# One-hots, gates, x split and x1 statistics of a two-layer graph network moved between engines and buffers

## The chip, the cores and the metric

The kernel runs on one core of a Trainium2 chip. The metric is the device time of one execution in microseconds. Engines are named as in the profile: PE is TensorE's matmul side and PEld its weight loads, DVE is VectorE, ACT is ScalarE, POOL is GpSimd, SP is SyncE (which here only issues DMAs).

## The reference, cut to what matters

Two graph layers over 6250 nodes of 256 features and 206250 edges that are sorted by `dst`, each layer followed by a residual and a layer norm:

```python
# layer 0
e   = relu(edge_attr @ ee_w1 + ee_b1) @ ee_w2 + ee_b2
agg = segment_sum(x[src] + e, dst)
h   = relu(ln(((1 + eps) * x + agg) @ w1 + b1)); h = relu(ln(h @ w2 + b2))
x1  = layernorm(x + relu(ln(x + h @ w3 + b3)))
# layer 1
h     = (x1 - mean(x1, axis=0)) * rsqrt(var(x1, axis=0) + eps) * gamma + beta
a_in  = segment_sum((h @ W_in + b_in)[src] * iw[:, None], dst)
a_out = segment_sum((h @ W_out + b_out)[dst] * ow[:, None], src)
xi    = concat(a_in, a_out) @ W_x2i + b_x2i;  hh = h @ W_h2h
gate  = sigmoid(xi_i + hh_i);  new = tanh(xi_n + hh_n)
out   = layernorm(x1 + new + gate * (h - new))
```

## The kernel before, in words

Nodes are kept in 49 blocks of 128 (`NB`), edges in 1620 tiles of 128 (`TILES`), 30 tiles to a chunk (`CT`), 54 chunks (`NCH`). The sums of a layer lie in `acc`, 128 partitions by 49 blocks by 512 numbers. Nothing schedules the code: each engine has a block of its own, its instructions run in the order in which they are written, and engines wait for one another on counted semaphores (`wait_ge`, `then_inc`). The stages follow one another, each a block that ends when all of its engines have ended.

1. `prepare` turns the edge lists into fields of a sort, and x into the table `x_plus_b2` in DRAM from which the first layer gathers. For seven groups of seven blocks: POOL adds b2 (line 277), DVE forms (1+eps)x + (x+b2) (line 392), ACT copies x+b2 rounded to fp32r into `high` (line 301), DVE subtracts that to get the low part (line 397), and SP stores both (lines 255 and 256). At the end ACT fills the right half of `acc` with relu(b1) (line 306).
2. `sum_edges` works in pairs of tiles, 15 pairs to a chunk, 5 to a third of a chunk. POOL gathers the rows of both tiles with one indirect DMA each (line 544) into `terms`, a ring of five pairs (`RING`), so that a gather waits until PE has summed the pair five before. It also needs the third's `index`, which SP loads once PE has finished the third two before. PE computes the hidden layer of the edges two pairs ahead (lines 565, 567), ACT applies the relu and rounds (line 652), DVE makes the low part (`low_parts`, line 727), and PE sums with the one-hots of the tile (line 582). Those come from DVE once per third: `one_hots` copies ten columns of `near` to PSUM (line 736) and compares them with the row 0..127 `iota` (line 738). They are stored to DRAM for the second layer. In the same loop DVE sorts the chunk into records: a scan (line 752), ranks (759, 765), slots and fields (774, 777) in steps 6 to 11 of a chunk.
3. `node_network` runs the three dense layers for each of the 49 blocks; the result x1 is put into both halves of `acc`.
4. `make_tables` computes the mean and variance of x1 over the nodes on DVE (96 `bn_stats` in a loop, line 1358), then h, and stores the tables `feat_in` and `feat_out`.
5. `sum_features` has six bodies of 54 groups of five tiles, and a short last part. For a group POOL gathers five tiles (line 1518) into a ring of three groups (`RING2`), ACT scales and rounds (line 1618), DVE makes the low part (line 1668), PE sums both with the stored one-hots (line 1568). In the same group PE builds two matrices from the records (line 1535: `left` by `right`) and applies them to a window of `feat_out` (line 1545). DVE makes `left` by comparing `iota` with a slice of `rec_at` (line 1678), both in SBUF, and `right` with four `tensor_scalar` (line 1681).
6. `gates`: for each block PE turns the sums and h (lines 1915, 1917) into `ps_t`, a ring of `TURNS` = 3, and multiplies into `ps_g` with 12 matmuls of 512 columns (lines 1928, 1930, 1934). DVE adds the bias (line 1979), ACT takes sigmoid and tanh (1962, 1963), DVE mixes (`mix`, lines 1984 to 1991) with four operations of which the first reads `ps_t`. PE's `turn(b)` waits for it:

```python
if b >= TURNS:
    pe.wait_ge(mixed, b - TURNS + 1)
```

PE's order is turn(b+1), multiply(b). DVE's is add_bias(b+1), mix(b).

Of the kernel before, what the change touches and what calls it, by code (L numbers as in the profile page):

```python
# [5 lines left out]
P = 128  # L6
ALU = mybir.AluOpType
# [10 lines left out]
C = 256  # L18
# [62 lines left out]
def gnn_kernel(nc, a, out):  # L81

    with ExitStack() as whole:
        def scratch(name, shape, dt):
# [29 lines left out]
            "far_ones": sb("far_ones", [P, 1]),  # L114
            "rank": sb("rank_sb", [P, TILES], BF16),
# [70 lines left out]
def prepare(nc, a, dram, t):  # L186
# [4 lines left out]
    with ExitStack() as s:  # L191
# [26 lines left out]
        loaded, x_loaded = n.sem("loaded"), n.sem("x_loaded")  # L218
# [14 lines left out]
        def _(sp):  # L233
# [6 lines left out]
            sp.dma_start(acc[:, :, 0:C], a["x"].rearrange("(b p) c -> p b c", p=P)).then_inc(x_loaded, 16)  # L240
# [10 lines left out]
            table = dram["x_plus_b2"].rearrange("(b p) c -> p b c", p=P)  # L251
            for q in range(QS):
                blocks = slice(q * SEED, (q + 1) * SEED)
                sp.wait_ge(low_ready, q + 1)
                sp.dma_start(table[:, blocks, 0:C], high[:, q % 2]).then_inc(xb_stored[q % 2], 16)
                sp.dma_start(table[:, blocks, C:2 * C], acc[:, blocks, C:2 * C]).then_inc(xb_stored[q % 2], 16)
# [3 lines left out]
        def _(pool):  # L260
# [12 lines left out]
            pool.wait_ge(loaded, 96)  # L273
            pool.wait_ge(x_loaded, 16)
            for q in range(QS):
                blocks = slice(q * SEED, (q + 1) * SEED)
                nc.gpsimd.tensor_tensor(acc[:, blocks, C:2 * C], acc[:, blocks, 0:C],
                                        b2[:].unsqueeze(1).to_broadcast([P, SEED, C]), ALU.add).then_inc(xb_ready, 1)
# [14 lines left out]
        @block.scalar  # L293
        def _(act):
            act.wait_ge(loaded, 96)
            for q in range(QS):
                blocks = slice(q * SEED, (q + 1) * SEED)
                act.wait_ge(acc_ready, q + 1)
# [4 lines left out]
            for k in range(2):  # L303
                act.wait_ge(xb_stored[k], (QS + 1 - k) // 2 * 32)
            for q in range(QS):
                nc.scalar.activation(acc[:, q * SEED:(q + 1) * SEED, C:2 * C],
                                     b1[:].unsqueeze(1).to_broadcast([P, SEED, C]), ACT.Relu)

        @block.vector
        def _(v):  # L310
# [14 lines left out]
            v.tensor_reduce(chunk_min[:], chunks(near), AX, ALU.min).then_inc(min_ready, 1)  # L325
            v.tensor_tensor(loop[:], srcf[:], near, ALU.is_equal)
# [60 lines left out]
            v.wait_ge(x_loaded, 16)  # L387
            then(v.tensor_scalar(eps[:], eps[:], 1.0, None, ALU.add))
            v.wait_ge(xb_ready, QS)
            for q in range(QS):  # L390
                blocks = slice(q * SEED, (q + 1) * SEED)
                v.scalar_tensor_tensor(out=acc[:, blocks, 0:C], in0=acc[:, blocks, 0:C], scalar=eps[:, 0:1],
                                       in1=acc[:, blocks, C:2 * C], op0=ALU.mult, op1=ALU.add).then_inc(acc_ready, 1)
            for q in range(QS):
                blocks = slice(q * SEED, (q + 1) * SEED)
                v.wait_ge(high_ready, q + 1)
                v.tensor_tensor(acc[:, blocks, C:2 * C].bitcast(F32R), acc[:, blocks, C:2 * C], high[:, q % 2], ALU.subtract
                                ).then_inc(low_ready, 1)


def sum_edges(nc, a, dram, t):
# [4 lines left out]
    with nc.cleanup_on_exit(), ExitStack() as s:  # L406
# [9 lines left out]
        hot = n.sb("hot", [P, 2, THIRD, P], F32R)  # L416
        terms = n.sb("terms", [P, RING, 2, 2, 2, C])
# [21 lines left out]
        put_near = ps_put[:, SORT_W:SORT_W + 2 * THIRD].rearrange("p (k t) -> p k t", k=2)  # L439
        put_rank = ps_put[:, SORT_W + 2 * THIRD:SORT_W + 2 * THIRD + CT]  # L440
# [9 lines left out]
        sort_put, near_put = n.sem("sort_put"), n.sem("near_put")  # L450
# [192 lines left out]
        def _(act):  # L643
# [10 lines left out]

            def turn_hots(c):
# [21 lines left out]
            def body(i, first=False):  # L677
                for u in range(BODY):
# [8 lines left out]
                    relu(i, u)  # L687

            bodies_of(act, body)
# [5 lines left out]
        def _(v):  # L695
# [3 lines left out]
            v.sem_inc(sort_used, 1)  # L699
            v.memset(again[:], 1.0).then_inc(turns_v, 1)  # L700
# [29 lines left out]

            def one_hots(i, q):
                third = i * 6 + q
                if not isinstance(third, int) or third >= 2:
                    v.wait_ge(summed, (third - 1) * RING)
                    v.wait_ge(hot_stored[q % 2], (i * 3 + q // 2) * 16)
# [1322 lines left out]
```

## Time and profile before

| | us |
|---|---|
| three runs | 6873.01, 6885.29, 6888.67 (median 6885.29) |
| profiled execution, its time | 6888.08 |
| its span | 6886.3 |
| PE busy in the span | 5864.0 (85%) |
| DVE busy | 4913.4 (71%) |
| POOL busy | 3446.3 (50%) |
| ACT busy | 2263.9 (33%) |

The profiled execution took 1.8 us more than its span and 2.8 us more than the median of the runs. Shares over the whole span say little, since the six stages follow one another with different limits: POOL works in stages 2 and 5 only. Each stage is read by itself: its stretch in a table of stretches, then who waits for whom in it, then single blocks, groups or chunks in the timeline. Times of instructions on PE overlap (a matmul's row lasts longer than the distance to the next one), so paces are read from starts.

### The profile page before, as it was taken

How to read it: one execution, taken by the hardware profiler on the slowest of the kernel's cores; microseconds unless marked ns; L12 is line 12 of the kernel's file. 1: busy time of each engine (PE TensorE's matmuls, PEld its weight loads, DVE VectorE, ACT ScalarE, POOL GpSimd, SP SyncE). 2: the span in 40 equal slices, each digit the busy share in tenths (PEclk: the TensorE clock that was granted, in tenths of full speed). 3: DMA queues.
4: the chain of work that ended last, by engine and by line, in shares of the span. 5: the costliest groups of instructions: out<-in, count | busy, mean ns of one | idle time of the engine just before them, and what ended most of it. 6: DMA issues, size and time to landing. Idle time of an engine off the chain costs nothing. (4 is left out here: it accounts for less than half of the span.)

```text
span 6886.3 us, 107612 instructions
## 1 busy us (share of the span) xinstructions
PE 5864.0 (85%) x27431; PEld 3523.9 (51%) x27431; DVE 4913.4 (71%) x9899; ACT 2263.9 (33%) x4792; POOL 3446.3 (50%) x3259
## 2 busy tenths in 40 slices
PE   0888888888888879999999689999999999998676
PEld 0444444444444445555555356666666666666332
DVE  6889999999899954444444677777777878776233
ACT  1222222332222223333333044444444444443111
POOL 1777777777777720000000077777777777774000
PEclk9999999999999989999999799999999999999888
DMA  4888888888888840000000556565656656555111
GB/s 164 251 255 256 258 259 258 255 256 257 257 253 261 259 134 5 5 5 5 5 5 5 181 178 182 174 184 175 181 167 184 186 172 186 166 177 137 53 42 33
DMA packets 625564, 1106.48 MB, mean 161 GB/s; under 512 B 129763, under 2 KB 403366, under 8 KB 624934
## 3 DMA queue, kind: packets, MB, share of 16 engines
q0 software_dynamic: 207360, 637.22, 31.5%
q1 hardware_dynamic: 364118, 352.52, 16.1%
q10 hardware_dynamic: 53712, 112.61, 5.0%
q8 instruction: 129, 2.11, 0.1%
q14 instruction: 245, 2.01, 0.1%
HBM read 942.97 MB, written 159.03 MB: 160 GB/s over the span
## 5 line engine op out<-in xcount | busy, mean ns | idle before, releaser
L1518 POOL DMA_INDIRECT sum_rows<-feat_in,sum_index x1620 | 1763.8, 1089 | 2062.2 <-DMA sum_index<-in_src 1504.7
L544 POOL DMA_INDIRECT sum_terms<-x_plus_b,sum_index x1620 | 1653.3, 1021 | 648.7 <-issue 443.1
L1545 PE MATMUL sum_ps_out<-sum_part,sum_near 128*128 128x512 f32 (+1 forms) x2808 | 1266.5, 574 | 54.9 <-ACT sum_part L1626 41.4
L582 PE MATMUL sum_ps<-sum_terms,sum_hot 128*128 128x512 f32 x3240 | 1000.2, 431 | 281.2 <-DMA sum_terms<-x_plus_b,sum_index 213.7
L1668 DVE SCALAR_TENSOR_TENSOR sum_rows<-sum_rows,sum_iw,sum_high 128x256 fp32r<-128x256 f32 x1620 | 672.8, 480 | 466.0 <-ACT sum_high L1618 465.1
L1618 ACT ACTIVATE sum_high<-sum_rows,sum_iw 128x256 fp32r<-128x256 f32 x1620 | 681.9, 496 | 895.2 <-DMA sum_rows<-feat_in,sum_index 854.4
L652 ACT ACTIVATE sum_terms<-sum_ps_h 128x512 fp32r<-128x512 f32 x812 | 485.6, 598 | 1435.2 <-PE sum_ps_h L567 1433.3
L582 PEld LDWEIGHTS sum_ps<-sum_terms,sum_hot 128*128 128x128 f32 x3240 | 569.9, 193 | 597.8 <-issue 262.5
L1535 PEld LDWEIGHTS sum_ps_part<-sum_right,sum_left 128*128 128x128 f32 x5292 | 681.0, 194 | 258.0 <-issue 149.2
L1535 PE MATMUL sum_ps_part<-sum_right,sum_left 128*128 128x128 f32 x5292 | 726.5, 280 | 86.0 <-DVE sum_right L1681 84.9
L1681 DVE TENSOR_SCALAR sum_right<-iota,sum_record 128x128 f32<-128x128 f32 x2646 | 756.1, 366 | 0.0
L727 DVE SCALAR_TENSOR_TENSOR sum_terms<-sum_ps_h,sum_terms 128x512 fp32r<-128x512 f32 x812 | 556.4, 687 | 213.5 <-ACT sum_terms L652 199.4
L1037 PE MATMUL net_ps_z<-net_w,net_act_t 128*128 128x512 f32 x1568 | 687.5, 597 | 0.2 <-ACT net_act_t L1115 0.2
L1545 PEld LDWEIGHTS sum_ps_out<-sum_part,sum_near 128*128 128x128 f32 x2808 | 473.9, 192 | 391.7 <-issue 313.3
L1626 ACT ACTIVATE sum_part<-sum_ps_part 128x512 f32<-128x512 f32 (+1 forms) x702 | 390.5, 563 | 495.2 <-PE sum_ps_part L1535 490.8
L1568 PE MATMUL sum_ps<-sum_high,sum_hot 128*128 128x256 f32 x1620 | 496.6, 341 | 9.1 <-DVE sum_rows L1668 9.1
L567 PE MATMUL sum_ps_h<-sum_w,sum_attr 64*128 64x256 f32 x3248 | 500.9, 388 | 0.0
L1678 DVE TENSOR_TENSOR sum_left<-iota,rec_at_sb 128x512 f32<-128x512 f32 (+1 forms) x702 | 458.8, 653 | 33.2 <-PE sum_ps_part L1535 29.0
L1037 PEld LDWEIGHTS net_ps_z<-net_w,net_act_t 128*128 128x128 f32 x1568 | 294.9, 191 | 358.8 <-issue 317.7
L777 DVE TENSOR_TENSOR sum_fields<-sum_oh_t,sum_ps_put 128x1250 bf16<-128x1250 bf16 x324 | 470.2, 1451 | 0.0
L1194 DVE TENSOR_TENSOR net_z<-net_ps_z,net_bias 128x512 f32<-128x512 f32 x196 | 135.6, 692 | 399.6 <-PE net_ps_z L1037 393.4
L1568 PE MATMUL sum_ps<-sum_rows,sum_hot 128*128 128x256 f32 x1620 | 404.4, 284 | 0.0
(226 smaller groups left out, 6777.1 us busy)
## 6 DMA issues: line engine op xcount, KB each, us to landing
hot<-sum_hot SPq DMA_DIRECT2D x162, 640.0 KB
sum_hot<-hot ACTq DMA_DIRECT2D x324, 320.0 KB
sum_near<-feat_out SPq DMA_DIRECT2D x702, 128.0 KB, 2.7
sum_attr<-in_edge_attr SPq DMA_DIRECT2D x324, 160.0 KB, 4.9
sum_terms<-x_plus_b,sum_index POOLq DMA_INDIRECT x1620, 3.7
sum_rows<-feat_in,sum_index POOLq DMA_INDIRECT x1620
acc<-in_x SPq DMA_DIRECT2D x1, 6272.0 KB, 26.8
x_plus_b<-prep_high SPq DMA_DIRECT2D x7, 896.0 KB, 4.4
```

What stands on the lines that cost most here:

```text
L544: pool.indirect_dma_start(out=terms[:, r, j, 0, :, :].rearrange("p h c -> p (h c)"), out_offset=None, in_=dram["x_plus_b2"], in_offset=bas ...
L567: mm = nc.tensor.matmul(ps_h[:, u % 2, j, 0:C], attr[rows, k, at, :], w1[rows, :], start=False, stop=True)
L582: mm = nc.tensor.matmul(ps[:], hot[:, (u // RING) % 2, 2 * (u % RING) + j, :], terms[:, r, j, :, half, :].bitcast(F32R), start=v + j + hal ...
L727: v.scalar_tensor_tensor(out=terms[:, u % RING, :, 1, 1, :].bitcast(F32R), in0=ps_h[:, u % 2, :, 0:C], scalar=0.0, in1=terms[:, u % RING, ...
L1037: mm = nc.tensor.matmul(ps_z[:, m, :], x, w[:, c, m * 512:(m + 1) * 512], start=c == 0, stop=c == len(chunks) - 1)
L1518: pool.indirect_dma_start(out=rows[:, r, j, :], out_offset=None, in_=dram["feat_in"], in_offset=bass.IndirectOffsetOnAxis(ap=index[:, g // ...
L1535: mm = nc.tensor.matmul(ps_part[:, c % 2, b, :], left[:, c % 2, b, :], right[:, c % 2, b, :], start=b == 0, stop=b == size - 1, skip_group ...
L1545: mm = nc.tensor.matmul(ps_out[:, k, 0:size, :].rearrange("p j n -> p (j n)"), near[:, c % WIN, k * P:(k + 1) * P], part[:, c % 2, 0:size, ...
L1568: mm = nc.tensor.matmul(ps[:, (g // CHUNK_GROUPS) % 2, 0:C], hot[:, r, j, :].bitcast(F32R), rhs, start=at + j + half == 0, stop=at == CHUN ...
L1618: ins = nc.scalar.activation(high[:, r, j, :], rows[:, r, j, :], ACT.Copy, scale=iw[:, bass.ds(q * GT + j, 1)])
L1668: ins = v.scalar_tensor_tensor(out=rows[:, r, j, :].bitcast(F32R), in0=rows[:, r, j, :], scalar=iw[:, bass.ds(q * GT + j, 1)], in1=high[:, ...
L1681: ins = v.tensor_scalar(right[:, c % 2, b, :], iota[:], record[:, 0, c, b:b + 1], record[:, 1, c, b:b + 1], ALU.is_equal, ALU.mult)
```

## The change

It touches five stages.

- `prepare`: x comes in seven DMAs on ACT's queue in place of one on SP's. DVE does the addition of b2 in place of POOL, group by group, before the work on the sort. SP stores the table ahead of the sort's arrays, and ACT's fill of a group with relu(b1) follows as soon as its store has landed.
- `sum_edges`: the one-hots are made by ACT in two steps. `distances` writes |near - iota| for each tile (ten ACTIVATEs of 128 columns to a third, spread as 3, 3, 2 and 2 behind the relu of four pairs), and one ACTIVATE of 1280 columns turns them to relu(1 - distance). DVE's two instructions are gone.
- `node_network`: DVE takes the statistics of block b-1 of x1 at the end of its body for block b (two `bn_stats`). `make_tables` has only those of the last block.
- `sum_features`: `iota` is copied to a PSUM bank once, and `left` is compared with that copy.
- `gates`: the ring `ps_t` has 5 places in place of 3.

```diff
@@ prepare, sync
-            sp.dma_start(acc[:, :, 0:C], a["x"].rearrange("(b p) c -> p b c", p=P)).then_inc(x_loaded, 16)
+            table = dram["x_plus_b2"].rearrange("(b p) c -> p b c", p=P)
+            for q in range(QS):
+                blocks = slice(q * SEED, (q + 1) * SEED)
+                sp.wait_ge(low_ready, q + 1)
+                sp.dma_start(table[:, blocks, 0:C], high[:, q % 2]).then_inc(xb_stored[q % 2], 16)
+                sp.dma_start(table[:, blocks, C:2 * C], acc[:, blocks, C:2 * C]).then_inc(xb_stored[q % 2], 16)
             sp.wait_ge(base_ready, 1)
@@ prepare, gpsimd
-                nc.gpsimd.tensor_tensor(acc[:, blocks, C:2 * C], acc[:, blocks, 0:C],
-                                        b2[:].unsqueeze(1).to_broadcast([P, SEED, C]), ALU.add).then_inc(xb_ready, 1)
@@ prepare, scalar
+                act.dma_start(acc[:, blocks, 0:C], a["x"].rearrange("(b p) c -> p b c", p=P)[:, blocks, :]
+                              ).then_inc(x_loaded[q], 16)
...
+            for q in range(QS):
+                blocks = slice(q * SEED, (q + 1) * SEED)
                 if q >= 2:
-                    act.wait_ge(xb_stored[q % 2], q // 2 * 32)
+                    hidden_of_none(q - 2)
+                act.wait_ge(xb_ready, q + 1)
@@ prepare, vector
+            for q in range(QS):
+                blocks = slice(q * SEED, (q + 1) * SEED)
+                v.wait_ge(x_loaded[q], 16)
+                v.tensor_tensor(acc[:, blocks, C:2 * C], acc[:, blocks, 0:C],
+                                b2[:].unsqueeze(1).to_broadcast([P, SEED, C]), ALU.add).then_inc(xb_ready, 1)
+                if q:
+                    low_parts(q - 1)
+                v.wait_ge(xb_ready, q + 1)
+                v.scalar_tensor_tensor(out=acc[:, blocks, 0:C], in0=acc[:, blocks, 0:C], scalar=eps[:, 0:1],
+                                       in1=acc[:, blocks, C:2 * C], op0=ALU.mult, op1=ALU.add).then_inc(acc_ready, 1)
+            low_parts(QS - 1)
@@ sum_edges, scalar
+            def distances(i, q, tiles):
...
+                for t_ in tiles:
+                    ins = nc.scalar.activation(gaps[:, t_, :], iota[:], ACT.Abs, scale=-1.0,
+                                               bias=near[:, bass.ds(third * THIRD + t_, 1)])
...
+            def one_hots(i, q):
...
+                    act.wait_ge(summed, (third - 1) * RING)
+                    act.wait_ge(hot_stored[q % 2], (i * 3 + q // 2) * 16)
+                act.wait_ge(gaps_ready, third + 1)
+                nc.scalar.activation(hot[:, q % 2], gaps[:], ACT.Relu, scale=-1.0, bias=one[:, 0:1]
+                                     ).then_inc(hot_ready, 1)
...
                     relu(i, u)
-
+                    q, at = u // RING + 1, u % RING
+                    if at < 4:
+                        distances(i, q, range(at * 3 - at // 3, min(at * 3 + 3 - at // 2, THIRD)))
+                    if at == 3:
+                        one_hots(i, q)
@@ sum_edges, vector
-                v.tensor_copy(put_near[:, q % 2], near[:, bass.ds(third * THIRD, THIRD)]).then_inc(near_put, 1)
-                v.wait_ge(near_put, third + 1)
-                v.tensor_tensor(hot[:, q % 2], iota[:].unsqueeze(1).to_broadcast([P, THIRD, P]),
-                                put_near[:, q % 2].unsqueeze(2).to_broadcast([P, THIRD, P]),
-                                ALU.is_equal).then_inc(hot_ready, 1)
@@ node_network, vector
+            def node_stats(b):
+                v.wait_ge(x1_stored, b + 2)
+                for c in range(CC):
+                    v.bn_stats(t["stats"][:, c, bass.ds(b, 1), :].rearrange("p b s -> p (b s)"),
+                               acc[:, bass.ds(b, 1), C + c * P:C + (c + 1) * P].rearrange("p b c -> p (b c)"))
...
                 output(b, last)
+                if not isinstance(b, int) or b:
+                    node_stats(b - 1)
@@ make_tables, vector
-            with v.Fori(0, NB // 6) as i:
-                for k in range(6):
-                    b = i * 6 + k
-                    for c in range(CC):
-                        v.bn_stats(stats[:, c, bass.ds(b, 1), :].rearrange("p b s -> p (b s)"),
@@ sum_features, vector
+            v.tensor_copy(put_iota[:, 0:P], iota[:]).then_inc(iota_put, 1)
+            v.wait_ge(iota_put, 1)
...
-                v.tensor_tensor(left[:, c % 2, 0:size, :], iota[:].unsqueeze(1).to_broadcast([P, size, P]), slot_dst,
+                v.tensor_tensor(left[:, c % 2, 0:size, :], put_iota[:, 0:P].unsqueeze(1).to_broadcast([P, size, P]), slot_dst,
                                 ALU.is_equal)
@@ gates
-    LOADS, TURNS = SEED, 3
+    LOADS, TURNS = SEED, 5
```

DVE in `prepare`, from the end of the loads on, before the change:

```order
L325 TENSOR_REDUCE prep_chunk_min<-near_first 128x54
L326 TENSOR_TENSOR prep_loop<-prep_srcf,near_first 128x1620
L327 TENSOR_SCALAR prep_tmp<-prep_srci 128x1620
L328 COPY prep_dsti<-near_first 128x1620
L329 CAST prep_sort<-prep_tmp 128x54x30
```

and now:

```order
L326 TENSOR_REDUCE prep_chunk_min<-near_first 128x54
L327 TENSOR_SCALAR prep_eps<-prep_eps 128x1
L339 TENSOR_TENSOR acc<-acc,prep_b 128x7x256
L344 SCALAR_TENSOR_TENSOR acc<-acc,prep_eps 128x7x256
L339 TENSOR_TENSOR acc<-acc,prep_b 128x7x256
L333 TENSOR_TENSOR acc<-acc,prep_high 128x7x256
L344 SCALAR_TENSOR_TENSOR acc<-acc,prep_eps 128x7x256
```

The split of x (three instructions to each of seven groups) stands ahead of the work on the sort, and holds the addition that POOL did.

ACT in `sum_edges`, the first pairs of the first chunk, before (`sum_terms` is the relu of a pair, `sum_oh_t` belongs to the sort):

```order
L652 ACTIVATE sum_terms<-sum_ps_h 128x2x256 x5
L658 ACTIVATE sum_oh_t<-sum_oh 128x1500
L652 ACTIVATE sum_terms<-sum_ps_h 128x2x256 x9
L665 ACTIVATE sum_rec_at<-sum_ps_rec 128x2x50
L667 ACTIVATE sum_ow<-sum_ps_rec 128x150
```

and now:

```order
L661 ACTIVATE sum_terms<-sum_ps_h 128x2x256
L670 ACTIVATE sum_gaps<-iota,near_first 128x128 x3
L661 ACTIVATE sum_terms<-sum_ps_h 128x2x256
L670 ACTIVATE sum_gaps<-iota,near_first 128x128 x3
L661 ACTIVATE sum_terms<-sum_ps_h 128x2x256
L670 ACTIVATE sum_gaps<-iota,near_first 128x128 x2
L661 ACTIVATE sum_terms<-sum_ps_h 128x2x256
L670 ACTIVATE sum_gaps<-iota,near_first 128x128 x2
L681 ACTIVATE sum_hot<-sum_gaps,sum_one 128x1280
L661 ACTIVATE sum_terms<-sum_ps_h 128x2x256
L687 ACTIVATE sum_oh_t<-sum_oh 128x1500
```

Between the relus of a third stand ten distances and the one-hots of the next third.

DVE in `sum_edges`, steps 7 and 8 of the first chunk (`sum_slot` and `sum_fields` belong to the sort), before:

```order
L774 TENSOR_TENSOR sum_slot<-sum_iota_b,sum_ps_put 128x640
L777 TENSOR_TENSOR sum_fields<-sum_oh_t,sum_ps_put 128x1250
L727 SCALAR_TENSOR_TENSOR sum_terms<-sum_ps_h,sum_terms 128x2x256
L736 COPY sum_ps_put<-near_first 128x10
L738 TENSOR_TENSOR sum_hot<-iota,sum_ps_put 128x1280
L774 TENSOR_TENSOR sum_slot<-sum_iota_b,sum_ps_put 128x640
```

and now:

```order
L801 TENSOR_TENSOR sum_slot<-sum_iota_b,sum_ps_put 128x640
L804 TENSOR_TENSOR sum_fields<-sum_oh_t,sum_ps_put 128x1250
L765 SCALAR_TENSOR_TENSOR sum_terms<-sum_ps_h,sum_terms 128x2x256
L801 TENSOR_TENSOR sum_slot<-sum_iota_b,sum_ps_put 128x640
L804 TENSOR_TENSOR sum_fields<-sum_oh_t,sum_ps_put 128x1250
```

The copy and the comparison no longer stand between the low part and the slots. In `sum_features` and `gates` no instruction changes its place.

## Rows read from the trace of the kernel before

**Rows 1.** Stages 2, 5, 6: length; PE, PEld, DVE, ACT, POOL busy (count); clock; DMA.
```profile
162.00:2482.00 2320.00, 1895.59 (x10272) 1023.65 (x10272) 2087.22 (x2558) 680.30 (x1029) 1653.77 (x1622) 0.97 0.83 254
3968.00:6385.00 2417.00, 2265.05 (x11752) 1587.14 (x11752) 1829.69 (x5223) 1075.96 (x2402) 1763.80 (x1620) 0.98 0.59 174
6385.00:6886.00 501.00, 356.26 (x784) 156.23 (x784) 160.45 (x400) 74.10 (x168) 0.00 (x0) 0.83 0.14 42
```

**Rows 2.** Waits 6400 to 6870: engine, line, releaser: us, times, longest.
```profile
PE gates_ps_t L1915 <- DVEq L1988: 121.5, 46, 2.6
```

**Rows 3.** Timeline of the gates: start, us, engine, line, [idle before].
```profile
6403.38 0.38 PE L1915 MATMUL gates_ps_t<-ident,acc 128*128 128x128 f32 x2
...
6411.77 0.41 PE L1915 MATMUL gates_ps_t<-ident,acc 128*128 128x128 f32 x2 [2.64 <-DVEq L1988]
...
6872.60 0.69 DVE L1979 TENSOR_TENSOR gates_pre<-gates_ps_g,gates_bias 128x512 f32<-128x512 f32 x1 [1.85 <-PE gates_ps_g L1934]
```

**Rows 4.** Line 1928 in the gates: min/median/max ns of a matmul.
```profile
L1928 PE MATMUL gates_ps_g<-gates_w_h,gates_h_t x193: 592/1057/1066, 6399.1 to 6868.5; 128*128 128x512 f32 x193
```

**Rows 5.** Waits of POOL in the edge sums, 160 to 2490.
```profile
POOL sum_terms L544 <- DMA sum_index<-in_src: 126.7, 55, 6.1
...
POOL sum_terms L544 <- PE sum_ps L582: 78.9, 128, 4.4
```

**Rows 6.** Timeline of the edge sums: a scan and the gather beside it.
```profile
1541.36 3.27 DVE L752 TENSOR_TENSOR_SCAN sum_upto<-sum_again,sum_oh 128x1500 bf16<-128x1500 bf16 x1
...
1541.75 3.64 POOL L544 DMA_INDIRECT sum_terms<-x_plus_b,sum_index  x1 [0.30 <-issue]
```

**Rows 7.** Groups of lines: the one-hots on DVE, busy us and mean ns.
```profile
L738 DVE TENSOR_TENSOR sum_hot<-iota,sum_ps_put 128x1280 fp32r<-128x1280 f32 x163 | 242.5, 1488 | 5.6
```

**Rows 8.** Timeline of ACT: five scalings of 256 columns; five fills of 1792.
```profile
5003.36 2.11 ACT L1618 ACTIVATE sum_high<-sum_rows,sum_iw 128x256 fp32r<-128x256 f32 x5 [2.67 <-DMA sum_rows<-feat_in,sum_index]
...
153.70 8.02 ACT L306 ACTIVATE acc<-prep_b 128x1792 f32<-128x1792 f32 x5
```

**Rows 9.** Gathers of the feature sums, 4375 to 4745: count, busy us, mean ns.
```profile
L1518 POOL DMA_INDIRECT sum_rows<-feat_in,sum_index x267 | 288.8, 1081 | 93.7 <-issue 76.2 <-PE sum_ps L1568 17.5
```

**Rows 10.** Timeline there: the first and the last stretched gather beside a left.
```profile
4378.97 0.69 DVE L1678 TENSOR_TENSOR sum_left<-iota,rec_at_sb 128x512 f32<-128x512 f32 x1
4379.46 1.00 POOL L1518 DMA_INDIRECT sum_rows<-feat_in,sum_index  x1 [0.30 <-issue]
...
4731.65 0.69 DVE L1678 TENSOR_TENSOR sum_left<-iota,rec_at_sb 128x512 f32<-128x512 f32 x1
4731.83 1.34 POOL L1518 DMA_INDIRECT sum_rows<-feat_in,sum_index  x1 [0.30 <-issue]
```

**Rows 11.** Timeline of PE: starts of four groups of the second body.
```profile
4372.19 0.58 PE L1568 MATMUL sum_ps<-sum_high,sum_hot 128*128 128x256 f32 x1
...
4399.18 0.68 PE L1568 MATMUL sum_ps<-sum_high,sum_hot 128*128 128x256 f32 x1
...
4405.59 0.68 PE L1568 MATMUL sum_ps<-sum_high,sum_hot 128*128 128x256 f32 x1
...
4738.05 0.68 PE L1568 MATMUL sum_ps<-sum_high,sum_hot 128*128 128x256 f32 x1
```

**Rows 12.** Statistics of x1 in the tables: ns of one, first and last start.
```profile
L1358 DVE BATCH_NORM_STATS2 tab_stats<-acc x96: 274/285/295, 3828.0 to 3850.9; - x96
```

**Rows 13.** Timeline of the network: DVE's wait behind the last output of a body.
```profile
2611.73 0.69 DVE L1194 TENSOR_TENSOR net_z<-net_ps_z,net_bias 128x512 f32<-128x512 f32 x1 [6.07 <-PE net_ps_z L1037]
```

**Rows 14.** Timeline of prepare: DVE's start, POOL's additions beside DVE, the first pass on x.
```profile
12.37 1.00 DVE L323 CAST prep_srcf<-prep_srci 128x1620 f32<-128x1620 int32 x1 [11.28 <-DMA prep_eps<-in_eps]
...
30.78 27.44 POOL L277 TENSOR_TENSOR acc<-acc,prep_b 128x1792 f32<-128x1792 f32 x7 [28.94 <-DMA acc<-in_x]
...
34.82 3.88 DVE L347 TENSOR_SCALAR prep_base_i<-prep_base_i 128x54 int32<-128x54 int32 x1
...
95.02 2.08 DVE L392 SCALAR_TENSOR_TENSOR acc<-acc,prep_eps 128x1792 f32<-128x1792 f32 x1
```

More of the change, by code:

```diff
@@ L216, in prepare @@
         ps_far = n.ps("ps_far", [P, 512])
-        loaded, x_loaded = n.sem("loaded"), n.sem("x_loaded")
+        loaded, x_loaded = n.sem("loaded"), [n.sem(f"x_loaded{q}") for q in range(NB // SEED)]
         ident0, pool_done, ones_set = n.sem("ident0"), n.sem("pool_done"), n.sem("ones_set")
@@ L325, in _, with low_parts @@
             v.tensor_reduce(chunk_min[:], chunks(near), AX, ALU.min).then_inc(min_ready, 1)
+            then(v.tensor_scalar(eps[:], eps[:], 1.0, None, ALU.add))
+            def low_parts(q):
+                blocks = slice(q * SEED, (q + 1) * SEED)
+                v.wait_ge(high_ready, q + 1)
+                v.wait_ge(acc_ready, q + 1)
+                v.tensor_tensor(acc[:, blocks, C:2 * C].bitcast(F32R), acc[:, blocks, C:2 * C], high[:, q % 2], ALU.subtract
+                                ).then_inc(low_ready, 1)
+            for q in range(QS):
+                blocks = slice(q * SEED, (q + 1) * SEED)
+                v.wait_ge(x_loaded[q], 16)
[7 more added lines that the diff above has]
+            low_parts(QS - 1)
             v.tensor_tensor(loop[:], srcf[:], near, ALU.is_equal)
@@ L385, in _ @@
             v.tensor_copy(t["far_count"][:, 1:2], total[:])
[L387 to L398, printed above, removed]
 def sum_edges(nc, a, dram, t):
@@ L416, in sum_edges @@
         hot = n.sb("hot", [P, 2, THIRD, P], F32R)
+        gaps = n.sb("gaps", [P, THIRD, P])
+        one = n.sb("one", [P, 1])
         terms = n.sb("terms", [P, RING, 2, 2, 2, C])
@@ L653, in relu @@
                                      ).then_inc(high_ready, 1)
+            def distances(i, q, tiles):
+                third = i * 6 + q
+                if 0 in tiles and (not isinstance(third, int) or third):
+                    act.wait_ge(hot_ready, third)
+                for t_ in tiles:
+                    ins = nc.scalar.activation(gaps[:, t_, :], iota[:], ACT.Abs, scale=-1.0,
+                                               bias=near[:, bass.ds(third * THIRD + t_, 1)])
+                if THIRD - 1 in tiles:
+                    ins.then_inc(gaps_ready, 1)
+            def one_hots(i, q):
+                third = i * 6 + q
+                if not isinstance(third, int) or third >= 2:
+                    act.wait_ge(summed, (third - 1) * RING)
[3 more added lines that the diff above has]
+                                     ).then_inc(hot_ready, 1)
             def turn_hots(c):
@@ L687, in body @@
                     relu(i, u)
+                    q, at = u // RING + 1, u % RING
[3 more added lines that the diff above has]
+                        one_hots(i, q)
+            act.wait_ge(ones_set, 1)
+            distances(0, 0, range(THIRD))
+            one_hots(0, 0)
             bodies_of(act, body)
@@ L699, in _ @@
             v.sem_inc(sort_used, 1)
+            v.memset(one[:], 1.0)
             v.memset(again[:], 1.0).then_inc(turns_v, 1)
@@ L1245, in make_tables @@
         B = 4
-        assert NB % B == 1 and NB % 6 == 1
+        assert NB % B == 1
         h_t = n.sb("h_t", [P, B, CC, P])
```

50 lines of the change are left out of this document (15 added, 35 removed).

## The prediction, made before the changed kernel had run

> **What bounds the kernel now.** I read the stages one by one: first the table of stretches, then who waits for whom, then the timeline of one block, chunk or group. In the table [rows 1] the edge sums take 2320 us with DVE at 90%, PE at 82% and DMA at 83%, the feature sums 2417 us with PE at 94%, and the gates 501 us with PE at 71% and a granted clock of 0.83. No engine fills a stage, so the pace has to be found in the waits.
>
> In the gates PE waits 121.5 us in 46 blocks for DVE's semaphore behind the addition of line 1987 [rows 2]. The reader should see the loop in it: turn(b+1) needs mix(b-2), and DVE does mix(b-2) only behind add_bias(b-1), which needs PE's last product. So PE stands 2.64 us in each block while DVE adds the bias and mixes. The wait costs twice: the first products behind it run at the lower level. Line 1928's matmuls show 592 ns at the least and 1057 ns in the median [rows 4], and PE did nothing for 2.64 us before they start; 1057 ns is the 1.2 GHz level, 592 ns the 2.4 GHz level.
>
> In both sums the pace is POOL's. A free gather takes 0.95 us and 0.30 us pass before the next one [rows 6, 9], so 1.25 us each. In the edge sums 30 gathers make 37.5 us of a chunk of 2320/54 = 43.0 us. The rest is a scan that stretches one gather per chunk by 2.7 us at most [rows 6], about 2.25 us in the mean of 54, and waits for the index and for PE [rows 5]: without their 0.30 us, (126.7 - 55 x 0.3) + (78.9 - 128 x 0.3) = 150.7 us, 2.8 us per chunk. 37.5 + 2.25 + 2.8 = 42.55 explains the chunk. In the feature sums 267 gathers of one body have a mean of 1081 ns where a free one takes 948 [rows 9]: five with their 0.30 us make 6.90 us, and PE's groups, started at 4372.19 and, 53 later, at 4738.05, come every 6.90 us [rows 11]. While PE still has a lead it needs 6.41 us for a group (4399.18 to 4405.59). PE, 94% busy over the stage [rows 1], follows POOL.
>
> **The change part by part.** *Gates.* With five places turn(b+1) needs mix(b-4), two blocks older, and the 2.64 us go. What is late next? DVE has 160/49 = 3.3 us of work per block and ACT 1.5 us [rows 1], DMA is at 14%, so PE itself. A block at the upper clock without the wait ran from 6403.38 to 6411.77 - 2.64, 5.75 us [rows 3], of which the last matmul's drain overlaps the next turn: I take 5.6 us. The 48 blocks from 6403.38 to 6872.60 took 469.2 us, 9.78 each. They become 48 x 5.6 = 268.8 us: **-200 us**. Ends: at 5.75 us -193; at 5.5 us -205. The clock is part of this: at the lower level line 1928's four matmuls would take up to 4 x (1057 - 592) ns = 1.9 us more per block, but PE has no idle left ahead of them, and in the feature sums, where PE is as busy, the clock is 0.98 [rows 1].
>
> *Edge sums.* DVE loses per third 1.49 us [rows 7] and a small copy, 0.16 us: 5 us per chunk of 38.7 us. Nothing is gained by DVE being shorter as such. But the index wait falls on the first third of a chunk: SP loads that index when PE has finished the third two before, and PE is held in steps 5 to 10, where DVE has no idle and one of the three comparisons. That one, 1.6 us, comes straight off a wait of some 2.1 us; the one in step 3 comes off partly. I take 2.0 us of the 2.8 per chunk, 54 x 2.0 = **-108 us**; ends 0.8 (half of one comparison) and 2.8 us, -43 and -150. The scan's 2.25 us stay. ACT takes the work: five scalings of 256 columns come in 2.11 us, 0.42 us each, and five fills of 1792 in 8.02 us, 1.60 us each [rows 8]; the slope is 0.77 ns per column, so a distance of 128 costs 0.32 us and the one-hots of 1280 cost 1.21 us. 30 x 0.32 + 3 x 1.21 = 13.2 us on top of 680/54 = 12.6: 26 us of a chunk of 41. Behind ACT's new waits stand only relus. A relu is held by at most 2 x 0.32 + 1.21 = 1.9 us, and PE works two pairs (5 us) ahead. The waits of the one-hots (`summed`, `hot_stored`) are those that DVE had at the same pair. I put ACT's cost at nothing; the cover is these 15 idle us per chunk.
>
> *Feature sums.* A comparison with `iota` in SBUF reads two operands from there. The gather at 4731.83 began inside one (4731.65 to 4732.34) and lasted 1.34 us [rows 10]; free ones last 0.95. Of the 267, 79 are stretched so, the first by 0.05 and the last by 0.39 us, 26.8 us in all, 0.50 us per group. Gathers beside a comparison or a product with one operand in PSUM (line 738 in the edge sums among them) are not stretched. Without it POOL needs 6.90 - 0.50 = 6.40 us per group. Now PE is late next: 6.41 us, plus two moves in six groups and the own rows in each 27, about 0.22 us in the mean: 6.63. The saving is 0.27 x 53 groups x 6 bodies = **-86 us**. Ends: -25 (low_parts, with both operands in SBUF, now meets more gathers, and PE and POOL at nearly the same pace wait for each other in turn) and -115 (PE near 6.5). The comparison itself gets no shorter, 0.69 us by rows 10; one ahead of the loop copies `iota`, 0.2 us.
>
> The Trainium skill speaks against this term. Its page "SBUF — State Buffer", section "Who interferes with whom", says that a `tensor_tensor` takes only the read side of the port pair that DVE and GpSimd share and did not hold up a DMA issued by GpSimd, since making descriptors needs the write side (which the page calls inferred). By that the term would be 0. Rows 10 say otherwise.
>
> *Tables.* 96 statistics from 3828.0 to 3850.9 + 0.3 [rows 12] stand alone on DVE's way to the first h: **-23 us**. *Network.* Two of them, 2 x 0.285 = 0.57 us per block, come in behind the output. DVE next adds a bias to the first half of a product and then waits 6.07 us for the second half [rows 13]: cost 0, and at most 49 x 0.57 = 28 us if that cover were gone.
>
> *Prepare.* During POOL's seven additions, 27.4 us, small DVE steps of 54 columns each last as long as one of them, 3.88 us [rows 14]; free ones take 0.2 to 0.3. That returns 7 x 3.6 = 25 us. DVE's way from 12.4 to 95.0 was 82.6 us; now it is 82.6 - 25 + 21 passes of 2.08 us (43.7) + seams (2) = 103 us. The start comes later, as x (6.3 MB) now shares the DMA with the first loads: 8 us, so 20 + 103 = 123, and the store of the sort's 2.4 MB ends at about 136 in place of 153.70 + 8.02 = 161.7 [rows 8], since stores and fills run beside DVE: **-25 us**, ends -10 and -33.
>
> **Sum.** 200 + 108 + 86 + 23 + 25 = 442 us against the profiled execution: 6888 - 442 = 6446; the median lay 3 us below it, so **6443 us**.
>
> **The rivals.** A: left does not free the gathers, or PE was the bound: 6443 + 86 = 6529 us. For it: PE is 94% busy in the stage. The Trainium skill's page on SBUF, named above, speaks for it too. Against it: both engines show the 6.90 us, and rows 10 the stretch. Chance 0.11. B: the edge sums gain nothing, since the index stays as late, or ACT delivers relus later and DVE only waits: 6443 + 108 = 6551. For it: DMA at 83%. Chance 0.12. C: in the gates another wait takes the place of the one removed, for instance SP's: the load of block 7q+14 stands in its queue behind the store that waits for `normalise`. At half the gain 6443 + 100 = 6543. Against it: the load then still has three blocks, 17 us. Chance 0.07. Two of A, B, C at once, 6620 to 6660: 0.04. D: slower. ACT becomes the bound of the edge sums. The other stages give 334 us, 6.2 us per chunk, so ACT would have to fill 43.0 + 6.2 = 49.2 us: from (49.2 - 12.6 - 3.6)/30 = 1.1 us per distance on. At the 1.60 us of a fill a chunk takes 64.2 us and the kernel 6888 + 54 x 21.2 - 334 = 7699. Against it: 256 columns take 0.42 us, and the program loads ACT's table once ahead of the loop. Chance 0.015. The Trainium skill, "ScalarE: Activation LUTs", "Rules for kernel authors", would leave relu and its like on VectorE, up to about 3 times faster; by the rows it is 1.65 us against 4.4 us per third, and it only counts if ACT has no room. E: a part does not do what it says: the rings or the copy change nothing, within 0.2%: 0.01.
>
> **How the numbers follow.** The forecast has 0.63; a little over 0.01 is for more than 530 us. Its own range by the ends is 6360 to 6550; the likelier part with A, B and C gives 6375 to 6556, which leaves out the pairs of rivals, D and E. Faster by over 0.2% (14 us, about what a measurement of this kernel tells from none): 0.97, same 0.01, slower 0.02.
>
> **What would show it.** Gates: no wait of line 1915's turns for DVE's semaphore, all of the 1057 ns matmuls near 592, blocks of 5.6 us. Feature sums: mean of a gather near 0.99 us, groups of 6.6 us, POOL waiting for PE. Edge sums: POOL's index waits down from 127 to under 40 us, ACT busy near 1400 us, chunks of 41 us. Tables 23 us shorter, network as long as before, prepare ending near 136 us with small steps of 0.2 us. I am wrong if a distance takes over 0.5 us, if the index waits stay, or if PE idles in the gates at another semaphore.

## The result and the profile after

The changed kernel takes 6513.81 us in the median of four runs (6511.65 to 6515.65), the kernel before 6885.43 us. The ratio is 0.9463 with an interval of 0.9447 to 0.948. The forecast was 6443 us with a range of 6375 to 6556, so the time lies in the range, 71 us above the forecast. By the number alone the rivals A (6529), C (6543) and B (6551) are all nearer than the forecast; the stages tell which of them holds.

The profiled execution took 6512.62 us with a span of 6510.8 us. The stages by the same marks in both traces (first gather, PE's first turn of the network, last matmul of line 1061, which is line 1037 before, first gather of the feature sums, PE's first turn of the gates, end):

| stage | before, us | after, us | measured | forecast |
|---|---|---|---|---|
| prepare, to the first gather | 168.7 | 132.5 | -36 | -25 |
| edge sums | 2333.4 | 2342.2 | +9 | -108 |
| network | 1266.4 | 1265.2 | -1 | 0 |
| tables | 200.9 | 178.0 | -23 | -23 |
| feature sums | 2425.4 | 2303.5 | -122 | -86 |
| gates | 491.5 | 289.4 | -202 | -200 |

One stage is off by the whole of its term, two gave more than their terms, and the other three came as worked out.

The stretches of the three large stages, with the columns of rows 1 (length; PE, PEld, DVE, ACT, POOL busy; granted clock; DMA):

```profile
132.00:2457.00 2325.00, 1892.57 (x10272) 1034.75 (x10272) 1835.71 (x2219) 1355.65 (x2811) 1666.27 (x1620) 0.96 0.84 253
3917.00:6205.00 2288.00, 2214.80 (x11748) 1574.28 (x11749) 1836.49 (x5223) 1108.74 (x2400) 1614.08 (x1620) 0.98 0.62 184
6205.00:6510.00 305.00, 276.39 (x791) 132.32 (x789) 159.94 (x400) 69.37 (x170) 0.00 (x0) 0.96 0.23 70
```

Against rows 1: in the edge sums DVE gave 251 us and ACT took 675, and the stage is no shorter. In the feature sums PE is at 97%. In the gates PE is at 91% with a clock of 0.96 in place of 0.83.

**Gates.** The line of the first products, from the fourth block to the last but one, and PE's turns (start, us, engine, line):

```profile
L1955 PE MATMUL gates_ps_g<-gates_w_h,gates_h_t x180: 592/592/595, 6240.7 to 6488.0; 128*128 128x512 f32 x180
```

```profile
6229.12 0.38 PE L1942 MATMUL gates_ps_t<-ident,acc 128*128 128x128 f32 x2
6234.71 0.38 PE L1942 MATMUL gates_ps_t<-ident,acc 128*128 128x128 f32 x2
6240.30 0.38 PE L1942 MATMUL gates_ps_t<-ident,acc 128*128 128x128 f32 x2
```

Where rows 4 had a median of 1057 ns, the lower level, all 180 matmuls now take 592 to 595 ns, the upper level. The wait of rows 2 is gone. A block is 5.59 us long.

**Feature sums.** POOL's gathers in the middle of the second body, to be read against rows 9:

```profile
L1543 POOL DMA_INDIRECT sum_rows<-feat_in,sum_index x266 | 265.5, 998 | 84.0 <-issue 78.8 <-PE sum_ps L1593 5.1
```

```profile
4300.66 0.58 PE L1593 MATMUL sum_ps<-sum_high,sum_hot 128*128 128x256 f32 x1
...
4649.89 0.68 PE L1593 MATMUL sum_ps<-sum_high,sum_hot 128*128 128x256 f32 x1
```

The mean of a gather fell from 1081 to 998 ns. PE's groups, 53 of them between these two starts, come every (4649.89 - 4300.66)/53 = 6.59 us in place of 6.90. In this stretch PE is busy all the time and waits for nobody, so POOL no longer sets the pace. It is close behind: five gathers with their 0.30 us take 5 x 1.298 = 6.49 us, and its own waits for PE, which the prediction named as a sign, did not grow (5.1 us where rows 9 show 17.5).

**Edge sums.** POOL's waits in the stage (engine, line, releaser: us, times, longest), to be read against rows 5:

```profile
POOL sum_terms L553 <- DMA sum_index<-in_src: 115.5, 44, 6.0
POOL sum_terms L553 <- PE sum_ps L591: 90.1, 150, 2.9
```

126.7 and 78.9 us before, 115.5 and 90.1 now: the wait for the index, which the prediction had falling under 40 us, is nearly as long as it was. The sum over all 54 chunks says the same: 2.8 us of waits per chunk before, 2.7 after. ACT's new work came as worked out: `distances` take 392 ns in the median alone and 0.33 us of ACT's time when several follow one another, and the one-hots of 1280 columns 1.36 us.

**Prepare.** DVE's small steps of 54 columns, which rows 14 show with 3.88 us each:

```profile
80.62 0.19 DVE L368 TENSOR_SCALAR prep_base_i<-prep_base_i 128x54 int32<-128x54 int32 x1
80.85 0.19 DVE L369 CAST prep_base_f<-prep_base_i 128x54 f32<-128x54 int32 x1
81.07 0.25 DVE L370 TENSOR_SCALAR shift<-prep_base_f,prep_lane 128x54 f32<-128x54 f32 x1
...
118.24 0.34 SPq L256 DMA_DIRECT2D sort_in<-prep_sort  x1
```

### The profile page after: what moved, and what is told of

The parts are those of the page before. It is cut to its first block and busy times, and to the rows that moved or that the text cites. A ratio compares the mean times of both kernels' runs of the same rounds, so it can differ in the third digit from the quotient of the medians.

```text
span 6510.8 us, 110496 instructions
## 1 busy us (share of the span) xinstructions
PE 5729.5 (88%) x27431; PEld 3496.9 (54%) x27431; DVE 4664.3 (72%) x9582; ACT 2972.2 (46%) x6585; POOL 3282.1 (50%) x3252
## 5 line engine op out<-in xcount | busy, mean ns | idle before, releaser
L1543 POOL DMA_INDIRECT sum_rows<-feat_in,sum_index x1620 | 1614.1, 996 | 2064.6 <-DMA sum_index<-in_src 1479.0
L670 ACT ACTIVATE sum_gaps<-iota,near_first 128x128 f32<-128x128 f32 x1630 | 540.7, 393 | 1.4 <-DVE sum_earlier_b L745 1.4
L1705 DVE TENSOR_TENSOR sum_left<-sum_put_iota,rec_at_sb 128x512 f32<-128x512 f32 (+1 forms) x702 | 460.2, 656 | 36.7 <-PE sum_ps_part L1560 32.6
```

Of the source, the lines that this page charges most:

```text
L670: ins = nc.scalar.activation(gaps[:, t_, :], iota[:], ACT.Abs, scale=-1.0, bias=near[:, bass.ds(third * THIRD + t_, 1)])
L1543: pool.indirect_dma_start(out=rows[:, r, j, :], out_offset=None, in_=dram["feat_in"], in_offset=bass.IndirectOffsetOnAxis(ap=index[:, g // ...
```

## Why the edge sums gained nothing, read from the two traces

The first gather of a chunk waits for an index. Follow it backwards, in the kernel before. POOL's gather, SP's loads, PE's sums and DVE's work, each from the timeline of its engine:

```profile
1574.27 0.94 POOL L544 DMA_INDIRECT sum_terms<-x_plus_b,sum_index  x1 [2.67 <-DMA sum_index<-in_src]
...
1566.50 1.43 SPq L479 DMA_DIRECT2D sum_attr<-in_edge_attr  x2
1568.11 0.47 SPq L505 DMA_DIRECT2D sum_index<-in_src  x1
...
1565.06 1.17 PE L582 MATMUL sum_ps<-sum_terms,sum_hot 128*128 128x512 f32 x4
...
1562.15 0.69 DVE L727 SCALAR_TENSOR_TENSOR sum_terms<-sum_ps_h,sum_terms 128x512 fp32r<-128x512 f32 x1 [0.17 <-ACT sum_terms L652]
1562.76 0.16 DVE L736 COPY sum_ps_put<-near_first 128x10 f32 x1
1562.95 1.49 DVE L738 TENSOR_TENSOR sum_hot<-iota,sum_ps_put 128x1280 fp32r<-128x1280 f32 x1
```

PE ends the last pair of the middle third at 1565.06 + 1.17 = 1566.23. SP wakes, issues two loads of edge attributes, and only then the index, at 1568.11. The gather starts at 1574.27, 8.04 us behind PE's end (7.9 in the mean of 50 chunks). And DVE's comparison of that third (1562.95) stands **behind** the low part (1562.15) that PE's last pair needs. It cannot hold that pair, only the next ones.

The same place in the changed kernel:

```profile
1532.88 1.18 PE L591 MATMUL sum_ps<-sum_terms,sum_hot 128*128 128x512 f32 x4
...
1534.33 1.43 SPq L488 DMA_DIRECT2D sum_attr<-in_edge_attr  x2
1535.94 0.47 SPq L514 DMA_DIRECT2D sum_index<-in_src  x1
...
1542.16 0.95 POOL L553 DMA_INDIRECT sum_terms<-x_plus_b,sum_index  x1 [3.03 <-DMA sum_index<-in_src]
```

PE's end is at 1534.06, and the gather starts 8.10 us later (8.2 in the mean). I took for each of the 15 pairs of a chunk the distance from the start of its gather to PE's end of its sum, as the mean of 50 chunks:

| pair | 4 | 5 | 7 | 9 | 10 | 11 | 13 | 14 |
|---|---|---|---|---|---|---|---|---|
| before, us | 9.5 | 6.8 | 8.6 | 9.52 | 9.6 | 10.3 | 11.0 | 10.3 |
| after, us | 7.8 | 7.0 | 8.7 | 9.52 | 9.0 | 8.9 | 9.5 | 8.9 |

DVE's comparisons did hold PE, but elsewhere: by 1.4 to 1.6 us in most of the last third (0.6 at pair 10), whose end releases the index of the *second* third, and by 1.7 us at pair 4, the end of the first third, which releases the index of the last. Those two indices cost little before: the gap ahead of the gather that uses them was 0.5 us in the mean, where a free one is 0.30, and ahead of the first gather of a chunk it was 2.4. Pair 9, on which the late index hangs, has 9.52 us in both. So the loop of a chunk is: gather of the middle third, 9.5 us to PE's end, 8.1 us to the next index, and neither term has DVE's comparison in it. That is a reading; the runs below try it. What makes up the 9.5 us was not taken apart.

## The experiments

Times are medians in us. Each run is compared with the kernel before on the same chip (6884.36, 6874.36 and 6875.7 in the three groups of runs), and the ratio and its interval are of that pair.

**1. The one-hots on ACT alone, in the kernel before.** The whole of `sum_edges` is that of the changed kernel, the rest as before.

> The kernel before with the one-hots of the edge sums moved to ACT and nothing else. The prediction had this part at -108 us: 6777 us. The theory after the result (index path): the first gather of a chunk waits for an index that SP asks for when PE has ended the middle third, 8.1 us before the gather, and DVE's comparisons hold PE only in the last third, so nothing is gained: 6885 us, up to 10 us more. The waits of the first gather of a chunk stay at 2.2 to 2.4 us, ACT's busy time grows by some 680 us.

Measured: 6866.08, ratio 0.9975 (0.9963 to 0.9988), 18 us less. By the marks above the edge sums are 6 us shorter, and the feature sums, whose code is the same, 15 us. The expectation of no gain was off by a little: the interval says 8 to 25 us less. POOL's waits for the index are 99.0 us in 42 waits, from 126.7 in 55, and the gap ahead of the first gather of a chunk is 2.35 us in the mean, from 2.44. So of the 108 us of the prediction's term 6 are there, as the index path says.

**2. The order of two loads.** In the changed kernel SP issues the index first:

```diff
-                    load_attr(k, tile, RING)
                     sp.dma_start(index[:, k, :], a["src"][:, bass.ds(tile, THIRD)]).then_inc(index_loaded[k], 16)
+                    load_attr(k, tile, RING)
```

> The changed kernel in which SP issues a third's index ahead of the two loads of edge attributes and not behind them. Index path: the index comes 1.6 us earlier, and the first gather of a chunk waits 0.8 us in place of 2.4: 54 x 1.6 = 86 us less, 6428 us. Rival (ACT gave back what DVE saved, or the stage is bound by the transfers of the gathers, DMA share 84%): the order of SP's loads changes nothing, 6514 us.

Measured: 6398.53, ratio 0.9291 (0.9275 to 0.9306): 115 us less than the changed kernel for the order of two lines on an engine that computes nothing. POOL's waits in the stage:

```profile
POOL sum_terms L553 <- PE sum_ps L591: 68.8, 185, 2.1
POOL sum_terms L553 <- DMA sum_index<-in_src: 14.4, 20, 4.0
```

The wait fell from 115.5 to 14.4 us, which is more than the 1.6 us per chunk of the two issues. One of the waits that are left, SP's issue and the gather:

```profile
1421.63 0.34 SPq L513 DMA_DIRECT2D sum_index<-in_src  x1
...
1426.81 0.94 POOL L553 DMA_INDIRECT sum_terms<-x_plus_b,sum_index  x1 [1.70 <-DMA sum_index<-in_src]
```

The traces show both parts. In the mean of 50 chunks the index is issued 0.32 us behind PE's end in place of 1.96, and the gather starts 4.8 us behind the issue in place of 6.2. So the index also landed sooner, by 1.4 us at least. Why it did (the two larger loads are no longer ahead of it) was not tried by itself.

**3. The index a third earlier, in both kernels.** Three places for the index, and SP loads the next third's:

```diff
-        index = n.sb("index", [P, 2, THIRD], I32)
+        index = n.sb("index", [P, 3, THIRD], I32)
...
                     load_attr(k, tile, RING)
-                    sp.dma_start(index[:, k, :], a["src"][:, bass.ds(tile, THIRD)]).then_inc(index_loaded[k], 16)
+                    if not last or q < 5:
+                        load_index(i * 6 + q + 1, (q + 1) % 3)
```

> The changed kernel with three places for the index, each third's index loaded one third (12.5 us) earlier. Index path: the waits of the first gather of a chunk for its index go, 54 x 2.4 = 130 us less, 6384 us, and chunks of 40.3 us. Rival (transfers bound the stage, DMA share 84%, or ACT with its relus holds PE): the wait comes back at other gathers as a wait for PE's sums, and less than half is gained, above 6450 us.

> The same with the kernel before, whose one-hots are DVE's. Index path alone: 54 x 2.2 = 119 us less, 6766 us. If DVE's one-hots hold PE once the index is out of the way (DVE has 38.7 us of work in a chunk that would be 40.3 us long), the gain is smaller: above 6800 us, and the difference to the gain of the changed kernel is what the one-hots on ACT are worth there.

Measured: the changed kernel 6371.6, ratio 0.9252 (0.9237 to 0.9268), 142 us less than without; the kernel before 6840.23, ratio 0.9929 (0.9912 to 0.9945), 44 us less. The first row is POOL's wait for PE in the changed kernel, the second in the kernel before, both with the early index:

```profile
POOL sum_terms L562 <- PE sum_ps L600: 69.5, 220, 0.8
```

```profile
POOL sum_terms L553 <- PE sum_ps L591: 182.1, 332, 2.1
```

With the index out of the way the one-hots on DVE do decide: PE's end of pair 13 lies 13.5 us behind its gather, the ring of five pairs gives 12.5, and POOL waits for PE. With the one-hots on ACT it is 10.2 us, and a chunk takes 40.07 us, which is 30 x 1.25 plus 2.47 of the scan and 0.1 more. So ACT's one-hots are worth 142 - 44 = 98 us with the early index (97 us by the marks of the stage), and 18 us where they are alone, of which the stage itself has 6. The two edits need each other: either limit covers the other.

**4. The scan in three.** What is left besides the free gathers is the scan. With the early index, `count_up` issues three scans of a third of the buckets one behind the other:

```diff
-                v.tensor_tensor_scan(upto[:].rearrange("p s t -> p (s t)"), again[:].rearrange("p s t -> p (s t)"),
-                                     oh[:].rearrange("p s t -> p (s t)"), 0.0, ALU.mult, ALU.add
-                                     ).then_inc(upto_ready, 1)
+                for lo, hi in ((0, 17), (17, 34), (34, 50)):
+                    ins = v.tensor_tensor_scan(upto[:, lo:hi].rearrange("p s t -> p (s t)"),
+                                               again[:, lo:hi].rearrange("p s t -> p (s t)"),
+                                               oh[:, lo:hi].rearrange("p s t -> p (s t)"), 0.0, ALU.mult, ALU.add)
+                ins.then_inc(upto_ready, 1)
```

> The changed kernel with the early index (6371.6 us), and DVE's scan of 1500 columns (3.27 us) written as three scans of 17, 17 and 16 buckets. The two gathers beside the scan are longer than free ones by 2.5 us a chunk together. If a gather is held up until the instruction beside it ends, it now waits for a third of the scan, 0.55 us in the mean: 54 x 1.9 = 100 us less, 6270 us. Rival: it is held up as long as DVE reads SBUF with both inputs, whatever the number of instructions: no change, 6372 us.

Measured: 6365.57, ratio 0.9255 (0.9238 to 0.9273) where 3 had 0.9252: no change, so by the time, the rival. The trace says otherwise. POOL's gathers beside the three scans, and the scans:

```profile
1503.52 1.38 POOL L562 DMA_INDIRECT sum_terms<-x_plus_b,sum_index  x1 [0.30 <-issue]
1505.21 1.85 POOL L562 DMA_INDIRECT sum_terms<-x_plus_b,sum_index  x1 [0.31 <-issue]
...
1502.94 3.37 DVE L789 TENSOR_TENSOR_SCAN sum_upto<-sum_again,sum_oh 128x510 bf16<-128x510 bf16 x3
```

The two gathers are together 1.3 us longer than free ones, where one scan cost 2.5 us, so cutting it did free POOL, by 1.2 us a chunk where I had 1.9. But POOL then waits 1.2 us a chunk for PE's sums, and PE in its turn waits for the whole scan:

```profile
1506.53 0.39 PE L614 MATMUL sum_ps_rank<-sum_oh,sum_earlier_b 128*128 128x510 bf16 x1 [1.61 <-DVE sum_upto L789]
```

**5. The scan in three steps.** Each third of the scan now stands in a step of its own, and PE's matmuls of a third of the ranks wait for that third alone:

```diff
-                if piece == 0:
-                    pe.wait_ge(upto_ready, c + 1)
+                pe.wait_ge(upto_ready, c * 3 + piece + 1)
...
+                    if 1 <= step <= 3:
+                        count_up(c, step - 1)
```

> The kernel with the early index and the scan in three (6365.6 us), and now each third of the scan stands in a step of its own on DVE, and PE's matmul of a third of the ranks waits only for that third. There PE idled 1.61 us a chunk for the whole scan, and POOL waited 1.2 us a chunk for PE's sums. If that idle time is what bounds the chunk, 1.0 us a chunk goes: 54 us less, 6312 us. Rival (PE is the bound by its own work, or the gathers' transfers are): within 10 us of 6366.

Measured: 6304.4, ratio 0.9165 (0.9144 to 0.9186), 61 us less than in 4. A chunk takes 38.81 us, 37.5 of which are 30 free gathers. This kernel is faster than the kernel before and the changed one. The stretch of its edge sums (columns as in rows 1):

```profile
132.00:2300.00 2168.00, 1869.67 (x10352) 1018.59 (x10353) 1840.82 (x2342) 1356.60 (x2829) 1597.60 (x1620) 0.99 0.87 276
```

The same kernel with the one-hots back on DVE:

> The same kernel with the one-hots of the edge sums back on DVE. If DVE's work decides there (38.7 us of it in a chunk of 39 to 40 us, as in the kernel before with the early index, 41.8 us a chunk), the chunk is some 1.9 us longer: about 100 us more than with the one-hots on ACT, 6415 us. Rival (with the scan spread out DVE no longer holds PE): under 20 us more.

Measured: 6541.4, ratio 0.9509 (0.9487 to 0.9531), 237 us more. That is far over the 100 us expected. A third of the scan, a read of the ranks and a comparison now stand in the same step, and PE waits for the read:

```profile
PE sum_ps_rank L612 <- DVE sum_place L778: 159.4, 50, 3.2
```

A chunk takes 43.2 us. So what the one-hots on DVE cost depends on the step they fall into, and 237 us is the price of this order, not of the comparison alone.

**6. The feature sums alone, in the kernel before** (`iota` copied to PSUM, nothing else):

> The kernel before with the feature sums of the changed kernel (iota copied to PSUM for the comparison of left) and nothing else. Where left held the gathers up, the whole of the stage's saving comes back: 6885 - 120 = 6765 us, mean gather 1.00 us in place of 1.09. If the saving came from another part of the change, less: the term of the prediction was 86 us, 6799 us.

Measured: 6767.96, ratio 0.9837 (0.9817 to 0.9857), 106 us less. By the marks the feature sums take 2308.6 us as against 2303.5 in the changed kernel and 2425.4 before. Its gathers in the page:

```profile
L1519 POOL DMA_INDIRECT sum_rows<-feat_in,sum_index x1620 | 1614.5, 997 | 2095.1 <-DMA sum_index<-in_src 1506.1
```

One operand in another memory, in an instruction that stays as long as it was (0.69 us), shortens 1620 instructions of another engine from 1089 to 997 ns and gives 117 of the stage's 122 us.

**7. Prepare alone, in the kernel before.**

> The kernel before with the prepare stage of the changed kernel and nothing else. The first gather came 36 us earlier in the changed kernel: 6885 - 36 = 6849 us. By the prediction's own term 25 us, 6860 us. If the later stages gave some back (the edge sums were 9 us longer in the changed kernel), 6858 us as well, but with the first gather at 132 us.

Measured: 6844.89, ratio 0.9955 (0.9941 to 0.9969), 29 us less in the medians and, by the ratio, 21 to 41. The first gather starts at 132.7 us. Both sizes that were expected lie in the interval; the mark says 36 us, and the edge sums took 2328.5 us, no longer than before.

**8. Four places in the gates' ring in place of five:** `TURNS = 4`.

> The changed kernel with four places in the gates' ring in place of five. PE's turn(b+1) then waits for mix(b-3), which DVE ends one block (5.8 us) before mix(b-2), 2.64 us of which were missing: no wait, 6514 us, blocks of 5.8 us as with five. If the wait returns in part, up to 48 x 1 = 48 us more.

Measured: 6513.35, ratio 0.9479 (0.9456 to 0.9501). The gates take 290.5 us as against 289.4. From 8 us into the stage on PE waits for nobody. One more place would have done; the fifth brings nothing.

## Why the prediction was right where it was, and wrong where it was

**The number, in the range by luck.** The edge sums, the second largest term, gave +9 us for -108. The feature sums and prepare gave 36 and 11 us more than their terms. Had they come as forecast, the time would have been some 6514 + 36 + 11 = 6561 us, outside the range that ends at 6556. The wider range of the prediction, "6360 to 6550" by the ends, is also added wrongly at its slow end: the small ends of the five terms are 193 + 43 + 25 + 23 + 10 = 294 us, and 6885 - 294 = 6591.

**Gates, right in mechanism and size** (-202 for -200). The loop of turn, bias and mix was the bound, PE itself is next, with 5.59 us for a block where 5.6 was taken, and the clock came back with the wait.

**Tables and network, right** (-23 and -1 for -23 and 0). The two statistics of a block stand in front of a wait of 5.55 us for PE, as the cover said.

**Feature sums, right in mechanism, too small by a third.** Run 6 shows that `left` held the gathers up. Two sizes were off. The group after is 6.59 us, not 6.63, worth 0.04 x 53 x 6 = 13 us. The rest lies in the sample: 0.27 us per group was read from one body, the second. From first gather to first gather (the last body to the gates) the six bodies gave 23, 17, 22, 14, 20 and 28 us, where the term had 14 for each. The last body before went from 5921.98 to 6302.17 for 53 groups, 7.17 us each, and its gathers had a mean of 1129 ns, not 1081:

```profile
L1518 POOL DMA_INDIRECT sum_rows<-feat_in,sum_index x252 | 284.5, 1129 | 77.2 <-issue 73.5 <-PE sum_ps L1568 3.7
```

The page's own mean over the stage was 1089 ns. The rule of the Trainium skill that was weighed there ("SBUF — State Buffer", "Who interferes with whom") would have made this term 0. Run 6 differs from the kernel before in that operand alone, and the term is over 100 us: the measurement decides.

**Prepare, right in mechanism, too small** (-36 for -25). The small steps take 0.19 to 0.25 us as forecast. I had let x delay the first loads by 8 us; DVE started its casts 2.3 us later (14.69 for 12.37). DVE's last step is at 118.5 us where 123 was taken, and the last store had landed some 7 us behind it, for which 13 had been allowed.

**Edge sums, wrong.** The step that failed is the sentence that PE "is held in steps 5 to 10, where DVE has no idle and one of the three comparisons. That one, 1.6 us, comes straight off a wait of some 2.1 us". The third had been named rightly, and so had the load that waits for it. But in DVE's order the comparison of that third stands behind the low part of the third's last pair, so it never held the pair on which the index hangs. I had counted what DVE did in a range of steps and not asked which of it stood ahead of the last pair. Runs 2 and 3 show that the wait for the index bounded the chunk (-115 and -142 us), and run 1 that the one-hots on ACT hardly touch it (6 us in the stage). That nothing ahead of pair 9 was DVE's comparison is read from the order of the code and from the 9.52 us in both traces; no run moved that comparison alone. Rival B, at 0.12, said just this: the index stays as late. Its time, 6551, is met once the two terms that came out larger are taken off: 6551 - 36 - 11 = 6504, plus the 9 us that the stage was longer, 6513.

The part's own cover held: relus held behind ACT's new work cost nothing to be seen, and a distance took 0.33 us for an estimate of 0.32. Rival D, ACT as the bound, was out of reach, with ACT at 58% of the stage. The factor of 3 that rival D quotes from the Trainium skill, "ScalarE: Activation LUTs", "Rules for kernel authors", is given there for bf16 operations with one source. The work moved here is f32, and no run here measures that factor.

**What stays open.** The edge sums of kernels with the same code there took 2342 us (the changed kernel) and 2331 us (with four places in the gates), so their +9 us is no larger than what differs from one kernel to the other. The feature sums of run 1 came out 15 us shorter with unchanged code, and 13 of them lie in the last body, where the kernel before has the slow gathers shown above; why they were slow there was not tried.

## What to carry to other kernels

A wait has a chain behind it, and a saving counts only if the instruction that is removed stands on that chain: write down the last instruction that the waiting one needs, and look at what stands ahead of it on its engine, not at how full the engine is around it. Before work is moved off a busy engine, look for the cheap limit that hides it. Here the order of two DMA issues was worth 115 us, more than the move of 250 us of work, which brought at most 18 us alone and 98 us once the index came early. And a size read from one period of a loop should be set against the mean over all of them that the page already gives.

## What the runs showed of the hardware that I had not expected

- How long a gather of POOL lasts depends on where DVE's operands lie. Beside a comparison with both inputs in SBUF gathers took up to 1.34 us for 0.95 [rows 10]; with one input in PSUM the stage's mean fell by 92 ns. The length of the single instruction counts too: one scan of 1500 columns cost the gathers beside it 2.5 us a chunk, three scans of a third each, back to back, 1.3 us.
- From the issue of a 10-column index (1535.94 and 1568.11) to the gather that uses it 6.2 us passed, and 8.1 us from the matmul that released it. That is no small part of the 12.5 us that the gathers of a third take. With the index issued first the mean fell from 6.2 to 4.8 us.
- In the middle third of a chunk of the changed kernel PE idled ahead of a pair and was busy from then on. The stretches there (length; PE busy; granted clock; DMA) show the granted clock at 1.00 in the idle, then 0.92, 0.50 (the level of 1.2 GHz), 0.77 and 1.00 again, all four with PE busy. In the same stretches the DMA engines are full; which of the two matters was not tried:

```profile
1521.00:1522.90 1.90, 0.16 (x2) 1.00 1.18 255
1522.90:1524.80 1.90, 1.88 (x10) 0.92 0.98 328
1524.80:1527.00 2.20, 2.08 (x4) 0.50 1.02 407
1527.00:1529.00 2.00, 1.93 (x10) 0.77 0.98 346
1529.00:1531.00 2.00, 2.00 (x17) 1.00 0.71 219
```
